# A DLRM tower on one core: gathered groups later in the one-hot stage, and the last chunk's bias by matmul

### Which function is being tuned?

```python
e = jnp.stack([tbl_0[ids[:, 0]], ..., tbl_26[ids[:, 26]]], axis=1)     # 512 x 27 x 128
dot = jnp.einsum('bnd,bmd->bnm', e, e)
z = dot.reshape(512, 27 * 27)[:, idx]                                  # the 351 pairs i < j
h = jnp.concatenate([z, dense_ctx], axis=1)                            # 512 x 367
h = jnp.maximum(h @ W_top1 + b_top1, 0.0)                              # 512 x 512
h = jnp.maximum(h @ W_top2 + b_top2, 0.0)                              # 512 x 256
y = h @ W_top3                                                         # 512 x 1
```

### What does the change do?

Seven of the nine groups in the first line of `ORDER` stand at other places among the `w`s; counted in `w`s before them, the first eight groups stood at 2, 4, 6, 8, 12, 14, 16 and 20, and stand at 2, 5, 8, 10, 13, 16, 18 and 20. For the last chunk, the second layer's accumulation starts with a matmul of the identity and the bias rows, in a bank of its own, in place of an addition on VectorE behind it; the copy of its packed pairs out of PSUM is done in three pieces, and the first layer's matmuls wait for one piece at a time. The two banks of the last chunk's first layer change places. The low parts of tables are made as before.

```diff
 ORDER = (
-    "wwgwwgwwgwwgwwwwgwwgwwgwwwwgwwowwoog"
+    "wwgwwwgwwwgwwgwwwgwwwgwwgwwgwwowwoog"
     "ffffpvvgrffffpTgvv1rgvv2Tffffp1gggr2gTffffp1r2T12"
 )
...
         def mlp_bank(c, i):
-            return turned_ps[i] if c == CHUNKS - 1 else mlp_ps[i]
+            return turned_ps[1 - i] if c == CHUNKS - 1 else mlp_ps[i]
...
         def h2_ps(c):
 
-            return mlp_bank(c, 0)[:, HALF:2 * HALF, :].rearrange("p a b -> p (a b)")
-
-        y_ps = mlp_ps[1][0:CHUNKS, 2, :]
+            return mlp_ps[c == CHUNKS - 1][:, HALF:2 * HALF, :].rearrange("p a b -> p (a b)")
+
+        y_ps = mlp_ps[1][0:CHUNKS, 0, :]
...
                 else:
 
-                    wait_turns(pe, len(turns) - 1)
+                    wait_turn(pe, len(turns) - 2)
+                    nc.tensor.matmul(h2_ps(c), ident[:], b2_sb[:], start=True, stop=False)
                 pe.wait_ge(tiles_copied, c + 1)
                 for t in range(T1):
                     for k in range(KT):
+                        if c == CHUNKS - 1 and t == 0 and k > 0:
+                            pe.wait_ge(tiles_copied, c + 1 + k)
                         last = nc.tensor.matmul(h1_ps(c, t), w1_sb[0:KSIZE[k], k, t * P:(t + 1) * P],
...
-                    last = nc.tensor.matmul(h2_ps(c), h1_sb[:, t, :], w2_sb[:, t, :], start=(t == 0), stop=(t == T1 - 1))
+                    last = nc.tensor.matmul(h2_ps(c), h1_sb[:, t, :], w2_sb[:, t, :], start=(t == 0 and c < CHUNKS - 1), stop=(t == T1 - 1))
...
                 dve.wait_ge(layer2, c + 1)
-                nc.vector.tensor_tensor(z_sb[:], h2_ps(c), b2_sb[:], ALU.add).then_inc(biased, 1)
-                dve.wait_ge(biased, c + 1)
-                nc.vector.scalar_tensor_tensor(z_sb[:], z_sb[:], 0.0, w3_sb[:], ALU.max, ALU.mult,
+                z = h2_ps(c)
+                if c < CHUNKS - 1:
+                    nc.vector.tensor_tensor(z_sb[:], z, b2_sb[:], ALU.add).then_inc(biased, 1)
+                    dve.wait_ge(biased, c + 1)
+                    z = z_sb[:]
+                nc.vector.scalar_tensor_tensor(z_sb[:], z, 0.0, w3_sb[:], ALU.max, ALU.mult,
                                                accum_out=y_sb[:, c:c + 1]).then_inc(y_made, 1)
...
             def tiles(c):
 
+                ps = turn_banks[bank_at[turn_at["tiles", c]]]
+                if c < CHUNKS - 1:
+                    act.wait_ge(tiled, c + 1)
+                    nc.scalar.copy(packed_t[0:PAIRS, :, c * P:(c + 1) * P], ps[0:PAIRS, 0:KT, :]).then_inc(tiles_copied, 1)
+                    return
+
                 act.wait_ge(tiled, c + 1)
-                nc.scalar.copy(packed_t[0:PAIRS, :, c * P:(c + 1) * P],
-                               turn_banks[bank_at[turn_at["tiles", c]]][0:PAIRS, 0:KT, :]).then_inc(tiles_copied, 1)
+                for k in range(KT):
+                    nc.scalar.copy(packed_t[0:PAIRS, k, c * P:(c + 1) * P], ps[0:PAIRS, k, :]).then_inc(tiles_copied, 1)
```

More of the change, by code:

```diff
@@ L136, in dlrm_tower_kernel @@
     bank_at = [n % (WIDE_BANKS if n <= LAST_WHOLE else 2) for n in range(len(turns))]
+    assert turns[-1][0] == "tiles" and bank_at[-2:] == [1, 0]
     with ExitStack() as ctx:
```

### What does the profiler show before the change?

The page is one execution under the profiler, slowest core; times in us unless marked ns, Lnnn a source line. Parts: engine busy times, 40 slices in busy tenths (PEclk is TensorE's granted clock), DMA queues, the critical chain, the costliest instruction groups (busy, mean ns, idle before and its releaser), DMA issues.

```text
span 110.7 us, 2391 instructions
## 1 busy us (share of the span) xinstructions
PE 97.9 (88%) x973; PEld 84.3 (76%) x973; DVE 78.2 (71%) x86; ACT 68.1 (61%) x111; POOL 64.3 (58%) x67
## 2 busy tenths in 40 slices
PE   4999996979799999049999999999999989988880
PEld 4596884847688887047899999999999977986860
DVE  4399999999999999916479979366132943197312
ACT  7299999979799999228397937231910195007120
POOL 2768777777786877777776777777774000000000
PEclk9999999999999999985999999999999999999999
DMA  1899968948868779996112121211122000000000
GB/s 17 328 271 393 332 176 295 244 148 281 196 218 280 134 264 161 375 349 167 49 47 56 47 65 44 67 49 53 47 64 59 1 0 0 6 0 0 6 0 1
DMA packets 6647, 14.65 MB, mean 132 GB/s; under 512 B 1686, under 2 KB 2458, under 8 KB 6636
## 3 DMA queue, kind: packets, MB, share of 16 engines
q1 hardware_dynamic: 4716, 10.56, 31.1%
q0 software_dynamic: 1920, 3.94, 12.8%
HBM read 14.49 MB, written 0.00 MB: 131 GB/s over the span
## 4 chain that ended last, share of the span: by engine, by line
PE 46%; POOL 27%; issue 9%; DMA 9%; DVE 3%; ACT 3%; SPq 0%; DVEq 0%; ACTq 0%
POOL rows L334 27%; PE prod_ps L392 14%; PE turned_ps L362 9%; DMA rows<-in_tbl,ids_sb 7%; PE prod_ps L362 6%; PE mlp_ps_dve L429 3%; PE turned_ps L417 3%; PE mlp_ps_dve L417 3%; PE mlp_ps_act L417 2%; DVE table_sb L471 2%; PE turned_ps L404 2%; PE turned_ps L375 2%; DMA ids_sb<-in_ids 2%; PE turned_ps L429 2%; ACT packed L453 1%
## 5 line engine op out<-in xcount | busy, mean ns | idle before, releaser
L334 POOL DMA_INDIRECT rows<-in_tbl,ids_sb x60 | 63.5, 1058 | 19.6 <-issue 17.7
L532 DVE TENSOR_TENSOR onehot<-ids_wide,mlp_ps_dve 128x1536 fp32r<-128x1536 int32 (+1 forms) x26 | 34.5, 1379 | 0.0
L516 DVE TENSOR_TENSOR table_lo<-table_sb,table_hi 128x1024 fp32r<-128x1024 f32 x12 | 14.6, 1220 | 5.5 <-ACT table_hi L593 5.5
L362 PE MATMUL prod_ps<-onehot,table_hi 128*128 128x512 f32 (+1 forms) x56 | 15.5, 400 | 0.0
L392 PE MATMUL prod_ps<-rows_t 128*59 128x54 f32 x512 | 15.3, 220 | 0.0
L392 PEld LDWEIGHTS prod_ps<-rows_t 128*59 128x59 f32 x512 | 14.8, 135 | 0.7 <-ACT rows_t L578 0.3
L471 DVE STREAM_TRANSPOSE table_sb<-prod_ps 128x864 f32<-128x864 f32 x8 | 8.2, 1062 | 9.8 <-PE prod_ps L392 9.1
L362 PE MATMUL prod_ps<-onehot,table_lo 128*128 128x512 f32 (+1 forms) x56 | 15.0, 392 | 0.0
L607 ACT ACTIVATE distance<-ids_wide,minus_row_no 128x512 f32<-128x512 int32 (+1 forms) x26 | 14.8, 621 | 0.1
L362 PE MATMUL turned_ps<-onehot,table_hi 128*128 128x256 f32 (+1 forms) x64 | 14.7, 355 | 0.1
L362 PE MATMUL turned_ps<-onehot,table_lo 128*128 128x256 f32 (+1 forms) x64 | 13.9, 341 | 0.0
(11 more groups left out here) (54 smaller groups left out, 107.3 us busy)
## 6 DMA issues: line engine op xcount, KB each, us to landing
table_sb<-in_tbl SPq DMA_DIRECT2D x12, 512.0 KB, 5.4
ids_wide<-in_ids_whole SPq DMA_DIRECT2D x10, 256.0 KB, 4.4
rows<-in_tbl,ids_sb POOLq DMA_INDIRECT x60, 3.9
w_sb<-in_w SPq DMA_DIRECT2D x1, 768.0 KB
w_sb<-in_w SPq DMA_DIRECT2D x1, 512.0 KB
w_sb<-in_w SPq DMA_DIRECT2D x1, 128.0 KB
b_sb<-in_b SPq DMA_DIRECT2D x1, 128.0 KB
packed_t<-in_dense SPq DMA_DIRECT2D x2, 10.0 KB
```

Of the source, the lines that this page charges most:

```text
L334: nc.gpsimd.indirect_dma_start(out=rows[:, c % ROWBUFS, slot - WHOLE, :], out_offset=None, in_=tables[slot][:, :], in_offset=bass.Indirect ...
L362: last = nc.tensor.matmul(ps[:].rearrange("d a b -> d (a b)")[:, 0:high - low], part[:, k % PARTBUFS, b * P:(b + 1) * P], onehot[:, k % PA ...
L516: nc.vector.tensor_tensor(table_lo[:, k % PARTBUFS, :], table_sb[:, k % TABLEBUFS, :], table_hi[:, k % PARTBUFS, :].bitcast(F32), ALU.subt ...
L532: nc.vector.tensor_tensor(onehot[:, k % PARTBUFS, blocks[0]:blocks[-1] + 1, 0:high - low], ids_wide[:, source(k) % TABLEBUFS, low:high].un ...
```

### What were the times without the change?

| what | value |
|---|---|
| median of 3 runs | 113.24 us (113.08 to 113.58) |
| profiled execution: its time, its span | 112.64 us, 110.7 us |
| TensorE matmul busy | 97.9 us (88%) |
| VectorE busy | 78.2 us (71%) |
| ScalarE busy | 68.1 us (61%) |
| GpSimd busy | 64.3 us (58%) |
| mean granted TensorE clock | 0.984 |

### What was expected?

The prediction took TensorE to set the pace almost alone behind its wait for the seventh group. Its terms, -5.3 + 0.4 - 0.5, gave about -5.4 us, so 107.8 us, range 106.9 to 109.8.

### Faster or slower?

Change in run time: -4.8%.

The changed kernel takes 107.55 us (107.53 to 107.67, median of 4 runs) where the kernel before took 113.16 us beside it; the ratio is 0.9515, with a 95% interval from 0.946 to 0.957.

What follows compares the result with a forecast made beforehand.

Steps and rivals of the forecast that it cites:

- 5.3 us from a wait that work moves into: TensorE before the seventh group: the ninth table runs inside the wait, the tenth starts at about 48.9 us, not 54.26.
- 0.4 us given back: Behind the tenth table: 0.4 us lost because the last group would be wanted at 86.2 us, and to other small waits.
- 0.5 us at the tail: At the end: the bias addition goes, 0.42 us, and the copy's pieces and bias matmul gain say 0.1 us.
- ahead of 47 us VectorE is busy without a gap: VectorE, busy without a gap up to 47.6 us, so the places of the earlier groups gain nothing themselves.
- the ninth table's 5.33 us: TensorE after the 4.03 us idle wait: the ninth table fills 48.93 to 54.26 us, with the granted clock fallen.
- the prediction's own times: TensorE in the new order: seventh group turned at 48.55 us again, tenth table following at about 48.9 us.
- the landing would not move with the order: Seventh group's rows, landed at 48.4 us: no shift, as the same gathers and loads are issued at the same pace.
- The bias addition: At the end of the kernel: this addition goes, saving 0.42 us.
- the bias matmul and the pieces of the copy about cancel: At the end of the kernel: these two edits nearly offset each other, say 0.1 us gained.

### Why was the prediction right?

The forecast was 107.8 us, from three terms: 5.3 us from a wait that work moves into, 0.4 us given back, 0.5 us at the tail, the last chunk's stretch at the end. Measured were 107.55 us (before 113.16), and in the spans 110.7 and 105.7 us.

- **Main cause: the seventh gathered group stood one table too early.** In the kernel before, TensorE waited 4.03 us for its rows and did nothing. The rows land about where they landed before (the group is transposed at 48.12 us, before at 48.55), but the ninth table now runs ahead of it. The kernel before with this group alone moved by one table took 108.49 us against 112.40; with the whole new order but the old tail it took 108.39 against 112.79, and with this one group and the new tail 107.71. The other five of the six moved groups bring no measurable part: ahead of 47 us VectorE is busy without a gap, as the prediction said. One run does not fit: with the old order and the new tail, one of ten runs took 107.27 us, the others 111.13 to 112.45. It left no trace, so what spared it stays open.
- **The 5.3 us are a wait and a clock.** The prediction read the ninth table's 5.33 us as the old cost, half as much again as at full clock. The granted clock was 0.53 behind the idle wait. With 36 transposes of the identity put into the wait, the rows came at about 48 us, little earlier than before, yet the ninth table took 3.8 us, and the kernel 110.61 us in place of 112.40. So about 1.6 us of the loss were the clock, and the rest (3.8 us) was the ninth table's own work, which now fits into the wait. The Trainium skill, page "TensorE: Matmul & The Clock Gate", section "HAM oscillation — how this bites in real kernels", tells of a matmul kernel whose waits for a DMA let the clock be throttled, so that the matmuls behind each wait start at the low clock. The trace agrees, with 0.53 behind the idle wait of 4.03 us and 1.00 behind the filled one.
- **The low clock also goes with the spread of the kernel before.** Of its twenty runs beside the experiments, seven had a mean granted clock of 0.968 or 0.969 and took 112.98 to 113.38 us; thirteen had 0.980 to 0.985 and took 111.81 to 112.79. All four runs of the changed kernel had 1.0 and lie between 107.53 and 107.67. That the clock is the cause of the spread was not tested.
- **The mis-sized term: what is given back.** The prediction allowed 0.4 us for it and looked for it at the last gathers. It was 1.45 us (5.75 us at the tenth table, 4.3 us at the pair products), and 1.19 us of it is the wait for the eighth group: its last gather is issued at 44.98 us and lands 6.73 us later, and what comes before it is done 5.7 us sooner now. The slack of the next transfer in the line was not worked out from its own issue and landing, although the trace of the kernel before had both: the same gather, issued at 45.01, landed 7.1 us later, at 52.1, while by the prediction's own times the tenth table (1.9 us) is done at about 50.8. At the last gathers nothing was lost: the last group is used at 87.17 us without a wait.
- **Why these rows land late.** The kernel loads 1.6 MB of weights for the MLP from 41 us on, beside the gathers of the seventh and eighth group. With those loads held back until the eighth group was there, the longest landing fell from 7.9 to 5.2 us and the wait from 4.03 to 1.72 us, but TensorE then waited 2.22 us for the ninth group, and the kernel took 110.53 us in place of 112.40. So the loads account for about 2.6 us of the lateness; the rest was not traced to a cause. The prediction's step that the landing would not move with the order held, 48.1 against 48.5 us. The Trainium skill, page "DMA: Bandwidth & Descriptors", section "Queues, rings and completion order", states that each transfer engine takes turns between the queues that have work for it; the landings of 7.9 and 5.2 us agree with sharing of that kind, but no run here shows the turns themselves.
- **The tail was under-sized, 0.5 against 0.7 us.** The bias addition brought 0.46 us, as forecast (0.42). The earlier start of the last first layer brought 0.3 us where 0.1 was allowed: the prediction let the bias matmul and the pieces of the copy about cancel, but that matmul runs while TensorE would wait for the first piece anyway. With the tail's edits alone, the stretch from the last packed pairs to the end was 8.3 us, before 9.0 and with the whole change 8.2.

The mechanism was right; that the sum came so close is in part luck, because the sizes were off in opposite directions: 5.75 - 1.45 + 0.7 = 5.0 us in the spans, against the forecast 5.3 - 0.4 + 0.5 = 5.4. Nearly all of the first term's extra 0.45 us is the landing, 0.43 us earlier in this trace; in the seven traces that keep the MLP's loads in place this group is transposed between 47.99 and 48.64 us. The 5.6 us between the medians hang on the kernel before as well, which took 113.16 us beside the changed kernel and 112.40 and 112.79 us beside the experiments.

### What carries over to other kernels?

When an in-order engine waits for a transfer, look for independent work behind the wait in its list whose operands are ready, and put it ahead; it costs one letter here and pays the wait and, on TensorE, the low clock behind it. Before summing, take the next two or three transfers as well, each from its own issue plus landing, because everything that speeds up runs into them. Holding other transfers back, instead, may hand much of the lateness to a later group: here a wait of 4.03 us became two, of 1.72 and 2.22 us.

### What did the runs show that was not expected?

Idle waits of 1.04 and 1.19 us (changed kernel) and of 1.72 and 2.22 us (MLP's loads held back) left the granted clock at 2.4 GHz; those of 4.03 us (kernel before) and of 3.88 us (old order with the new tail) did not, with 0.53 and 0.52 behind them. So the shorter waits that remain cost themselves only.

How long a gather takes on GpSimd depends on what VectorE does beside it. A gather takes 0.94 us as a rule, and up to 2.0 us when it starts while VectorE is in the subtraction that makes a low part. GpSimd after:

```profile
43.74 0.94 POOL L335 DMA_INDIRECT rows<-in_tbl,ids_sb  x1 [0.30 <-issue]
44.98 1.67 POOL L335 DMA_INDIRECT rows<-in_tbl,ids_sb  x1 [0.30 <-issue]
46.95 0.95 POOL L335 DMA_INDIRECT rows<-in_tbl,ids_sb  x1 [0.30 <-issue]
48.21 1.30 POOL L335 DMA_INDIRECT rows<-in_tbl,ids_sb  x1 [0.30 <-issue]
```

And VectorE:

```profile
44.61 1.22 DVE L523 TENSOR_TENSOR table_lo<-table_sb,table_hi 128x1024 fp32r<-128x1024 f32 x1
...
47.47 1.22 DVE L523 TENSOR_TENSOR table_lo<-table_sb,table_hi 128x1024 fp32r<-128x1024 f32 x1
```

The gathers issued at 44.98 and 48.21 start inside the subtractions at 44.61 and 47.47, and each ends about 0.8 us after them. Those at 43.74 and 46.95 had started before a subtraction began, and take 0.94 and 0.95. The Trainium skill, page "SBUF — State Buffer", section "Who interferes with whom", says that a VectorE instruction with two inputs in SBUF contends with a GpSimd instruction that reads SBUF; the rows agree, though no run here took the subtraction away. Two inputs are not the only case: in the kernel before, the gather at 67.16 us, which starts inside VectorE's plain copy of 67.00 to 67.59 us, takes 1.25 us. In the changed kernel the last two subtractions come earlier, and the gathers at 48.21 and 51.06 us take 1.30 and 1.34 us; the last gather is issued at 83.97 us in place of 83.72.
